# Turning x with DMAs and VectorE in five feed-forward blocks, and the identity added to the attention probabilities

## Chip, cores and metric

One core of a Trainium2 chip. The metric is the device time of one execution in microseconds; the median of three runs of the kernel before is 489.87 us (488.67 to 490.67).

## What is computed

x has shape (8, 256, 512), float32. The feed-forward part has a hidden size of 512 and an inner size of 1376; its weights are ternary times one scale.

```python
def ffn(x, w_gate, w_up, w_down):            # after a layernorm over the last axis
    xf = x / 128.0
    gate = einsum('bsh,ih->bsi', xf, w_gate)
    up = einsum('bsh,ih->bsi', xf, w_up)
    inter = silu(gate) * up
    q = trunc(clip(inter * 128, -128, 127)).astype(int8)
    down = einsum('bsi,hi->bsh', q.astype(float32), w_down)
    return trunc(clip(down * 128, -128, 127)).astype(int8)

def attn(x):                                 # x (b, c, l): a b x b softmax for each l
    q = transpose(x, (2, 0, 1))
    prob = softmax(einsum('lnc,lmc->lnm', q, q) / sqrt(c))
    return x + transpose(einsum('lnm,lmc->lnc', prob, q), (1, 2, 0))

x = x + 0.5 * ffn(layernorm(x))
x = x + attn(layernorm(x))
x = x + 0.5 * ffn(layernorm(x))
```

## The kernel before

The 2048 rows of x are 16 tiles of 128 rows, and stay in SBUF (`x_res`). Each feed-forward part (f = 0 before the attention, f = 1 behind it) goes over them in NB = 4 blocks of ST = 4 tiles, with the inner size in IT = 11 weight tiles. For each weight tile TensorE makes four sweeps of KC = 4 matmuls of 512 columns: gate and up, each with the high part of x (fp32r) and with the rest (f16). VectorE and ScalarE turn the products into integers, `q`, and 44 matmuls of the block (`down`) follow. The normalized x of the next block is transposed by TensorE between the last sweep and `down` (`turn_x`), and copied from PSUM by ScalarE (high part) and VectorE (rest). The attention works on the normalized h in 8 steps of 64 positions; VectorE and GpSimd add h itself to `x_res` (`add_h`). During f = 0 the weights are loaded a second time and checked against their ternary form.

Of the kernel before, what the change touches and what calls it, by code (L numbers as in the profile page):

```python
# [29 lines left out]
P = 128  # L30
# [12 lines left out]
class Signals:  # L43


    def __init__(self, sem, program, ternary):
# [26 lines left out]
        self.h_added = sem(f"{program}_h_added")  # L73
# [22 lines left out]
        if ternary:  # L96
            self.half_ready = sem(f"{program}_half_ready")
            self.row_max = sem(f"{program}_row_max")
            self.scales_ready = sem(f"{program}_scales_ready")
            self.down_max = sem(f"{program}_down_max")  # L100
            self.down_max_all = sem(f"{program}_down_max_all")
            self.down_scale = sem(f"{program}_down_scale")
            self.x_lo = sem(f"{program}_x_lo")
            self.sign_ready = sem(f"{program}_sign_ready")
            self.checked = sem(f"{program}_checked")
            self.worst_row = sem(f"{program}_worst_row")
            self.worst_all = sem(f"{program}_worst_all")
            self.verdict = sem(f"{program}_verdict")
# [11 lines left out]
def macaron(nc, x, w_gate, w_up, w_down, out):  # L120
# [10 lines left out]
    GR = 4  # L131
# [11 lines left out]
    CHECK0 = (IT + 1) // 2  # L143
    assert H == 512 and C % P == 0 and P % B == 0 and max(CHECK0 + IT, KC + IT, 16) <= H0

# [4 lines left out]
    with ExitStack() as ctx:  # L150
# [12 lines left out]
        xn = sb("xn", [P, ST, H], F32)  # L163

# [85 lines left out]
        zeros = sem("zeros")  # L250
# [11 lines left out]
        def at_least(eng, semaphore, value):  # L262

            if not (isinstance(value, int) and value <= 0):
                eng.wait_ge(semaphore, value)

# [24 lines left out]

        def add_h(eng, s, j, sts):

            for st in sts:
                tile = bass.ds(ST * j + st, 1)
                eng.wait_ge(s.h_done, ST * j + st + 1)
                eng.tensor_tensor(x_res[:, tile, :], x_res[:, tile, :], h_res[:, tile, :],  # L297
                                  ALU.add).then_inc(s.h_added, 1)

# [7 lines left out]
        def sync_program(m, sp):  # L307
# [42 lines left out]

            if m.ternary:
                for kind in range(3):
                    for i in range(IT):
                        load_again(kind, i)

# [6 lines left out]
            with sp.Fori(0, NB - 1) as j:  # L362
                store(j)
# [12 lines left out]
        def tensor_program(m, pe):  # L376
            s = m.s

            def turn_weight(slot):

                n = place[slot]
                i = slot % IT
                if slot >= down_slot:
                    pe.wait_ge(down_landed[i], 16 * m.loads)
                else:
                    pe.wait_ge(gate_up_landed[i], 32 * m.loads)
                at_least(pe, s.weight_ready, n - 3)
                if m.ternary and n in (2, 3):
                    pe.wait_ge(s.x_lo, n - 1)
                to = prep_bank(m, n)  # L390
                weights, one = (stage_upper, ident_bf16) if m.ternary else (stage, ident)
                for k in range(KC):
                    if slot >= down_slot:
                        dst, src, c = to[0:isz[i], k, :], weights[:, slot, P * k:P * k + isz[i]], P
                    else:
                        dst, src, c = to[:, k, 0:isz[i]], weights[0:isz[i], slot, P * k:P * k + P], isz[i]
                    last = nc.tensor.transpose(dst, src, one[0:c, 0:c])  # L397
                last.then_inc(s.turned_weight, 1)
# [5 lines left out]
            def turn_x(blk, sts=IN_ORDER):  # L404

                for n, st in enumerate(sts):
                    pe.wait_ge(s.ln_done, ST * blk + n + 1)
                    if st < 2:

                        at_least(pe, s.down_copied, ST * (blk - 2) + st + 3)  # L410
                        if isinstance(blk, int) and blk == (1 if m.ternary else 0):
                            pe.wait_ge(s.weight_ready, SLOTS)
                    else:

                        at_least(pe, s.silu_done if st == 2 else s.inter_done, blk * IT - 1)
                    to = quarters(TURN_BANKS[st])
                    for k in range(KC):
                        last = nc.tensor.transpose(to[:, k, :], xn[:, st, P * k:P * k + P], ident[:, :])  # L418
                    last.then_inc(s.turned_x, 1)
# [36 lines left out]
            def gate_up(blk, i, first):  # L456
# [8 lines left out]
                if not m.ternary:  # L465
                    sweeps = [(gate, hi), (up, hi)]
                elif first and i < 2:
                    sweeps = [(gate, hi), (up, hi), (gate, lo), (up, lo)]
                elif first:
                    sweeps = [(gate, hi), (gate, lo), (up, hi), (up, lo)]  # L470
                else:
                    sweeps = [(gate, hi), (gate, lo), (up, lo), (up, hi)]
# [20 lines left out]
            def down(blk, first):  # L493
# [13 lines left out]

                at_least(pe, s.down_copied, ST * (blk - 1) + 1)
# [34 lines left out]
            def ffn_block(f, j, first, last):  # L543
# [6 lines left out]
                if last:  # L550
                    down_of_last(f, blk)
                else:
                    turn_x(blk + 1)
                    down(blk, first)
# [22 lines left out]
            def first_scores_and_values(k, b):  # L577

                pe.wait_ge(s.grouped, CC * (k + 1))
                for c in range(CC):  # L580
# [3 lines left out]
                    if c == CC - 1:  # L584
                        last.then_inc(s.scores_ready, 1)
                    turn_value(k, b, c)
# [32 lines left out]
            def attend(k, b):  # L619

                turn_probs(k, b)
                if not (isinstance(k, int) and k == 0):
                    turn_values(k + 1, 1 - b)
                scores(k + 2, b)
                messages(k, b)
# [12 lines left out]
            first_scores_and_values(0, 0)  # L638
            first_scores_and_values(1, 1)
# [14 lines left out]
        def scalar_program(m, act):  # L654
# [18 lines left out]
            def keep_x(blk, st, n=None):  # L673

                act.wait_ge(s.turned_x, ST * blk + (st if n is None else n) + 1)
                nc.scalar.activation(m.xt[0][:, :, P * st:P * st + P], quarters(TURN_BANKS[st]),  # L676
                                     ACT.Copy, scale=X_SCALE if m.ternary else 1.0).then_inc(s.x_hi, 1)

# [101 lines left out]
            def end_of_last(f, blk):  # L780
# [6 lines left out]
                keep_down_part(f, blk, 0)  # L787
                halve_down(blk, 2)
                keep_down_part(f, blk, 1)
# [5 lines left out]
            def ffn_block(f, j, first, last):  # L795
                blk = NB * f + j
                for i in range(IT):
# [5 lines left out]
                    if last and i == IT - 1:  # L803
# [4 lines left out]
                        return  # L808
                    sign_of_inter(blk, i)
                    if m.ternary and f == 0 and not first:  # L810
                        sign_of_slot(j, i)
                if not last:
                    keep_x(blk + 1, 0)
                    keep_x(blk + 1, 1)
                keep_ints(blk, IT - 1)
                if not last:
# [46 lines left out]
            blocks(act, 0, ffn_block)  # L863
            keep_values(0, 0)
            exps(0, 0)
# [13 lines left out]
        def vector_program(m, dve):  # L879
# [19 lines left out]
            def ln_apply(blk, st, tile, n=None, part=None):  # L899
# [3 lines left out]
                at_least(dve, s.turned_x, n - ST + 1)  # L903
# [19 lines left out]
            def keep_x_rest(blk, st, n=None):  # L923
# [4 lines left out]
                                               m.xt[0][:, :, P * st:P * st + P].bitcast(F32),  # L928
                                               ALU.mult, ALU.subtract).then_inc(s.x_lo, 1)
# [57 lines left out]
            def ffn_block(f, j, first, last):  # L987
                blk = NB * f + j
                stats_at, apply_at = (3, 8) if first else (0, 6)
                for i in range(IT - 1 if last else IT):  # L990
                    if first and m.ternary and i + 1 < IT:
                        scales(i + 1)
                    if first and i == stats_at:
                        dve.wait_ge(x_landed[1], 16 * m.loads)
                    if not last and stats_at < i <= stats_at + ST:
# [20 lines left out]
                    if first and i == 5 and m.ternary:  # L1016

                        dve.wait_ge(s.down_max_all, 1)
# [5 lines left out]
                    double_inter(blk, i)  # L1024
                    if not last and i == IT - 2:
# [10 lines left out]
                if not last and m.ternary:  # L1036
                    for st in range(ST):
                        keep_x_rest(blk + 1, st)
# [16 lines left out]
            def end_of_last(f, j):  # L1055
# [37 lines left out]
                add_down(blk, 2, last_tile(2))  # L1093
                if attention_next:
                    h_add_eps(1)
                double_down_part(f, blk, 0)
                double_down_part(f, blk, 1)
                if attention_next:
                    h_stats_of_last(2)
                    h_aggregate_last(2)  # L1100
                add_down_part(f, blk, 0)
# [4 lines left out]
                if attention_next:  # L1106
# [8 lines left out]
                    for st in range(ST):  # L1115
# [69 lines left out]
            def softmax(k, b):  # L1185
# [4 lines left out]
                nc.vector.tensor_tensor(probs[b][:, :, :], probs[b][:, :, :],  # L1190
                                        inv[:, b, :].rearrange("p (g a) -> p g a", a=1).broadcast_to([P, GR, P]),
                                        ALU.mult).then_inc(s.probs_ready, 1)
# [26 lines left out]
            def attend(k, b):  # L1219
# [9 lines left out]
                if isinstance(k, int) and k == 0:  # L1229
                    add_h(nc.vector, s, NB - 1, range(ST))  # L1230
                    dve.wait_ge(s.h_added, NT)
# [32 lines left out]
            if m.ternary:  # L1264
# [3 lines left out]
                dve.wait_ge(zeros, 1)  # L1268
# [7 lines left out]
            add_h(nc.vector, s, NB - 2, range(2))  # L1276
            softmax(0, 0)
            mask_scores(1, 1)
            add_h(nc.vector, s, NB - 2, range(2, ST))
# [16 lines left out]
        def pool_program(m, pool):  # L1296
# [39 lines left out]
            if m.ternary:  # L1336
                halve_weights(range(2))
                pool.wait_ge(s.down_max, 1)
                nc.gpsimd.partition_all_reduce(down_max[:, 1:2], down_max[:, 0:1], P, RMAX).then_inc(s.down_max_all, 1)
# [8 lines left out]
            for j in range(1, NB - 1):  # L1348
                rstd_ln(j + 1)
                rstd_h(j - 1)  # L1350
                add_h(nc.gpsimd, s, j - 1, range(ST))
# [25 lines left out]
            if m.ternary:  # L1377
                pool.wait_ge(s.worst_row, 1)
                nc.gpsimd.partition_all_reduce(worst[:, 1:2], worst[:, 0:1], P, RMAX).then_inc(s.worst_all, 1)
                pool.wait_ge(s.worst_all, 1)  # L1380
# [19 lines left out]
        def pool_constants(pool):  # L1400
# [9 lines left out]
            nc.gpsimd.memset(scale_col[:, :], 0.0).then_inc(zeros, 1)  # L1410
            pool.wait_ge(constants, 2)
# [52 lines left out]
```

## Time and profile before

| | before |
|---|---|
| median of 3 runs | 489.87 us (488.67 to 490.67) |
| the profiled execution: its time, its span | 489.7 us, 487.9 us |
| TensorE (PE) busy | 469.6 us, 96% |
| VectorE (DVE) busy | 312.7 us, 64% |
| ScalarE (ACT) busy | 350.1 us, 72% |
| GpSimd (POOL) busy | 83.8 us, 17% |
| chain that ended last | PE 85%, DVE 6%, ACT 5%, issue 2%, DMA 1% |
| TensorE busy in 220 to 280 us (the attention) | 53.5 of 60 us |
| mean granted TensorE clock | 0.992 of full speed; 0.91 from 240 to 260 us |

The span is the part of the execution that the profiler's records cover. The chain of work that ended last is followed back from the last instruction, each step to what released it; its shares say which engine set the time. A busy TensorE is one with matmuls in its pipeline. The rows that carry more detail are in a section below.

### The profile page before, as it was taken

The numbers are of one execution on the slowest core, as the hardware profiler recorded it, in microseconds if no ns is written. First come the engines' busy times: TensorE is split into PE (matmuls) and PEld (weight loads), VectorE is DVE, ScalarE is ACT, GpSimd is POOL, SyncE is SP. The second block draws the span as 40 slices with busy tenths as digits, with TensorE's granted clock in tenths as the row PEclk, the third lists the DMA queues.
The fourth block names the chain that finished last, engine by engine and source line by source line (L and its number), as shares of the span: only waits on it lengthen the run. The fifth ranks groups of instructions, "written<-read, shape, count | busy, mean of one in ns | idle before, by whom it ended". The sixth has DMA issues, their size and how long they took to land.

```text
span 487.9 us, 7734 instructions
## 1 busy us (share of the span) xinstructions
PE 469.6 (96%) x2434; PEld 296.9 (61%) x2442; DVE 312.7 (64%) x650; ACT 350.1 (72%) x652; POOL 83.8 (17%) x144
## 2 busy tenths in 40 slices
PE   6999999999999999999799899999999999999994
PEld 3666646565566566656799656656565565656652
DVE  6456668777777857669987954555545645554434
ACT  3898777888787878875656456686677676776674
POOL 4332801432052302122311101000100010000000
PEclk9999999999999999999989999999999999999998
DMA  8992431221022200000000000002000200020002
GB/s 282 356 323 79 116 117 45 64 84 42 22 77 73 59 1 0 1 1 1 1 0 2 2 0 0 1 14 74 1 1 0 86 1 0 0 87 0 2 1 91
DMA packets 22468, 25.74 MB, mean 53 GB/s; under 512 B 2464, under 2 KB 12960, under 8 KB 22432
## 3 DMA queue, kind: packets, MB, share of 16 engines
q1 hardware_dynamic: 22432, 25.30, 16.4%
q8 instruction: 17, 0.28, 0.2%
q14 instruction: 19, 0.16, 0.1%
HBM read 21.10 MB, written 4.19 MB: 52 GB/s over the span
## 4 chain that ended last, share of the span: by engine, by line
PE 85%; DVE 6%; ACT 5%; issue 2%; DMA 1%; SPq 0%; ACTq 0%; DVEq 0%
PE bank L485 64%; PE bank L502 12%; PE bank L418 3%; PE bank L615 2%; PE bank L397 1%; PE bank L565 1%; DMA stage<-in_L_ffn_w_up_dram 1%; ACT stage L830 1%; DVE doubled L945 1%; ACT inter L718 1%; PE bank L592 1%; DVE x_res L297 1%; PE bank L605 1%; ACT signs L720 1%; ACT t_xhi L676 1%
## 5 line engine op out<-in xcount | busy, mean ns | idle before, releaser
L954 DVE SCALAR_TENSOR_TENSOR inter<-bank,up_scale,inter 128x512 f32<-128x512 f32 (+1 forms) x86 | 64.5, 751 | 97.5 <-PE bank L485 89.9
L945 DVE SCALAR_TENSOR_TENSOR doubled<-signs,inter 128x512 int16<-128x512 int8 (+1 forms) x116 | 80.5, 694 | 52.0 <-ACT signs L720 26.3
L485 PE MATMUL bank<-t_xhi,t_wup 128*128 128x512 f32 (+1 forms) x348 | 110.7, 439 | 0.0
L485 PE MATMUL bank<-t_xhi,t_wgate 128*128 128x512 f32 (+1 forms) x348 | 97.8, 402 | 0.8 <-ACT t_xhi L676 0.8
L693 ACT ACTIVATE signs<-inter 128x512 int8<-128x512 f32 (+1 forms) x86 | 54.0, 628 | 50.8 <-DVE inter L954 50.1
L485 PE MATMUL bank<-t_xlo,t_hgate 128*128 128x512 f16 (+1 forms) x348 | 90.2, 382 | 0.0
L485 PE MATMUL bank<-t_xlo,t_hup 128*128 128x512 f16 (+1 forms) x348 | 89.4, 379 | 0.0
L699 ACT ACTIVATE ints<-doubled 128x512 int8<-128x512 int16 (+1 forms) x116 | 72.7, 627 | 15.7 <-DVE doubled L945 15.5
L485 PEld LDWEIGHTS bank<-t_xhi,t_wup 128*128 128x128 f32 (+1 forms) x348 | 64.8, 186 | 20.4
L485 PEld LDWEIGHTS bank<-t_xhi,t_wgate 128*128 128x128 f32 (+1 forms) x348 | 63.7, 186 | 16.4 <-ACT t_xhi L676 1.1
L686 ACT ACTIVATE inter<-bank,silu_scale 128x512 f32<-128x512 f32 (+1 forms) x88 | 59.9, 681 | 19.0 <-PE bank L485 16.2
L485 PEld LDWEIGHTS bank<-t_xlo,t_hup 128*128 128x128 f16 (+1 forms) x348 | 34.2, 100 | 40.6 <-issue 1.6
L502 PE MATMUL bank<-t_wdown,stage 128*128 128x512 bf16 (+1 forms) x258 | 56.8, 379 | 0.3
L708 ACT ACTIVATE stage<-ints 128x512 bf16<-128x512 int8 (+1 forms) x86 | 54.2, 630 | 2.7
L485 PEld LDWEIGHTS bank<-t_xlo,t_hgate 128*128 128x128 f16 (+1 forms) x348 | 28.5, 101 | 43.5 <-issue 21.3
L502 PEld LDWEIGHTS bank<-t_wdown,stage 128*128 128x128 bf16 (+1 forms) x264 | 25.6, 98 | 30.1 <-ACT stage L708 0.6
L1303 POOL TENSOR_TENSOR ln_ve<-ln_mv,eps 128x1 f32<-128x1 f32 (+1 forms) x21 | 7.3, 347 | 175.0 <-DVE ln_mv L892 168.0
L718 ACT ACTIVATE inter<-bank,down_scale 128x512 f32<-128x512 f32 x30 | 20.4, 679 | 10.6 <-PE bank L502 10.4
L983 DVE SCALAR_TENSOR_TENSOR t_sign<-t_sign,scale_col,stage 128x512 int8<-128x512 int8 x33 | 24.2, 733 | 0.0
L975 DVE SCALAR_TENSOR_TENSOR x_res<-ints,x_res 128x512 int8 (+1 forms) x30 | 20.7, 689 | 4.9 <-ACT ints L699 4.7
L927 DVE SCALAR_TENSOR_TENSOR t_xlo<-bank,t_xhi 128x512 f16<-128x512 f32 x32 | 20.4, 683 | 3.2 <-ACT t_xhi L676 3.1
L885 DVE BATCH_NORM_STATS2 ln_st<-x_res 128x6 f32 (+1 forms) x28 | 18.9, 674 | 4.4 <-DMA x_res<-in_L_attn_x_dram 4.4
(104 smaller groups left out, 497.1 us busy)
## 6 DMA issues: line engine op xcount, KB each, us to landing
stage<-in_L_ffn_w_gate_dram SPq DMA_DIRECT2D x20, 256.0 KB, 5.5
stage<-in_L_ffn_w_up_dram SPq DMA_DIRECT2D x20, 256.0 KB, 3.9
stage<-in_L_ffn_w_down_dram SPq DMA_DIRECT2D x20, 256.0 KB, 4.6
out_dram<-x_res SPq DMA_DIRECT2D x15, 256.0 KB, 2.0
x_res<-in_L_attn_x_dram SPq DMA_DIRECT2D x3, 1024.0 KB, 9.5
x_res<-in_L_attn_x_dram SPq DMA_DIRECT2D x4, 256.0 KB, 3.7
stage<-in_L_ffn_w_gate_dram SPq DMA_DIRECT2D x2, 192.0 KB, 5.6
stage<-in_L_ffn_w_up_dram SPq DMA_DIRECT2D x2, 192.0 KB, 4.9
```

What stands on the lines that cost most here:

```text
L485: last = nc.tensor.matmul(to[0:isz[i], 0, :], w[:, k, P * i:P * i + isz[i]], m.xt[part][:, k, :], start=(opens and k == 0), stop=(closes a ...
L502: product = nc.tensor.matmul(bank[DOWN_BANK + st][:, 0, :], m.q[0:isz[i], i, P * st:P * st + P], m.wd[0:isz[i], i, :], start=(i == 0), sto ...
L686: nc.scalar.activation(inter[0:n, i % 2, :], bank[GATE_BANK + i % 2][0:n, 0, :], ACT.Silu, scale=silu_scale[0:n, i:i + 1] if m.ternary els ...
L693: nc.scalar.activation(signs[0:isz[i], i % 2, :], inter[0:isz[i], i % 2, :], ACT.Sign).then_inc(s.sign_done, 1)
L699: nc.scalar.activation(ints[0:n, p, :], doubled[0:n, p, :], ACT.Copy, scale=0.499).then_inc(s.int_ready, 1)
L708: nc.scalar.activation(m.q[0:isz[i], i, :], ints[0:isz[i], i % 2, :], ACT.Copy).then_inc(s.q_ready, 1)
L718: nc.scalar.activation(inter[:, p, :], y, ACT.Identity, scale=down_scale[:, 0:1] if m.ternary else 2 * ACT_SCALE)
L927: nc.vector.scalar_tensor_tensor(m.xt[1][:, :, P * st:P * st + P], quarters(TURN_BANKS[st]), X_SCALE, m.xt[0][:, :, P * st:P * st + P].bit ...
L945: nc.vector.scalar_tensor_tensor(doubled[0:n, p, :], signs[0:n, p, :], -0.5, inter[0:n, p, :], ALU.mult, ALU.add).then_inc(s.doubled, 1)
L954: nc.vector.scalar_tensor_tensor(inter[0:n, i % 2, :], bank[UP_BANK + i % 2][0:n, 0, :], up_scale[0:n, i:i + 1] if m.ternary else 2.0, int ...
L975: nc.vector.scalar_tensor_tensor(x_res[:, tile, :], ints[:, p:p + 1, :], 0.5, x_res[:, tile, :], ALU.mult, ALU.add).then_inc(s.block_done, 1)
L983: nc.vector.scalar_tensor_tensor(sign, sign, scale_col[:, bass.ds(slot, 1)], stage[:, CHECK0 + i, :], ALU.mult, ALU.not_equal, accum_out=v ...
```

## The change

- `move_x`: for the blocks 2, 3, 5, 6 and 7 of eight, 16 DMAs move the normalized x (`xn`, 1 MB) so that each group of 32 partitions holds its quarter of the columns for all row quarters. They are issued when the block's four tiles are normalized, which now starts at weight tile 4 instead of 6.
- `flip`: four VectorE transposes (blocks of 32 x 32) write the turned x back into `xn`. ScalarE (`keep_flipped_x`) and VectorE (`keep_flipped_rest`) read it from there. Column k of a chunk is now column k modulo 4, for the weights too (`k::KC`).
- TensorE leaves `turn_x` out in these blocks. `down` runs the first two tiles up to weight tile 10 before it needs the last integers.
- Sweeps: odd weight tiles start with the f16 sweeps, even ones with the fp32r sweeps; the last keeps the old order.
- Attention: `softmax` adds the identity to the probabilities, and `add_h` is gone. The first scores come before the transposes of the values; in step 0 the messages come before the next scores; masking of step 1 and two of the four last `h_apply` change places.
- Last tile: the order of a few ScalarE and VectorE operations.

```diff
+            def move_x(blk, count):
+                sp.wait_ge(s.ln_done, ST * (blk + 1))
+                for a in range(4):
+                    for c in range(4):
+                        sp.dma_start(x_quarters[32 * c:32 * c + 32, :, a, :],
+                                     xn[32 * a:32 * a + 32, :, P * c:P * c + P]).then_inc(s.x_moved, 16)
...
                     for i in range(IT):
                         load_again(kind, i)
+                        if kind and i == MOVE_AT - 1:
+                            move_x(kind + 1, kind)
...
             with sp.Fori(0, NB - 1) as j:
+                if m.ternary:
+                    move_x(NB + j + 1, 3 + j)
                 store(j)
...
                 else:
-                    sweeps = [(gate, hi), (gate, lo), (up, lo), (up, hi)]
+                    sweeps = [(gate, hi), (up, hi), (gate, lo), (up, lo)]
...
+                elif i % 2:
+                    sweeps = [(gate, lo), (up, lo), (gate, hi), (up, hi)]
+                elif i == IT - 1:
+                    sweeps = [(gate, hi), (gate, lo), (up, lo), (up, hi)]
...
+                if flips(m, first):
+                    for st in range(2):
+                        pe.wait_ge(s.down_copied, ST * (blk - 1) + st + 1)
+                        part(st, range(IT - 1))
+                    for st in range(2):
+                        part(st, [IT - 1]).then_inc(s.down_ready, 1)
+                    for st in range(2, ST):
+                        pe.wait_ge(s.down_copied, ST * (blk - 1) + st + 1)
+                        part(st, range(IT)).then_inc(s.down_ready, 1)
+                    return
...
-                    turn_x(blk + 1)
+                    if not flips(m, first):
+                        turn_x(blk + 1)
...
+            def keep_flipped_x(f, j, k):
+                if k == 0:
+                    act.wait_ge(s.up_ready, (NB * f + j + 1) * IT)
+                    act.wait_ge(s.x_flipped, ST * flipped_blocks(f, j))
+                nc.scalar.activation(m.xt[0][:, k, :], xn[:, k, :], ACT.Copy, scale=X_SCALE).then_inc(s.x_hi, 1)
...
+            def flip(f, j, st):
+                if st == 0:
+                    dve.wait_ge(s.x_moved, 256 * flipped_blocks(f, j))
+                nc.vector.transpose(xn[:, :, P * st:P * st + P].rearrange("p k (a t) -> p a k t", a=4),
+                                    x_quarters[:, st, :, :].rearrange("p a (r k) -> p a k r", k=KC)
+                                    ).then_inc(s.x_flipped, 1)
...
+                    if flips(m, first) and not last and i == IT - 1:
+                        flip(f, j, 2)
+                        flip(f, j, 3)
...
                     double_inter(blk, i)
+                    if flips(m, first) and not last and i == IT - 2:
+                        flip(f, j, 0)
+                        flip(f, j, 1)
...
             def attend(k, b):
 
                 turn_probs(k, b)
-                if not (isinstance(k, int) and k == 0):
-                    turn_values(k + 1, 1 - b)
-                scores(k + 2, b)
-                messages(k, b)
+                turn_values(k + 1, 1 - b)
+                if isinstance(k, int) and k == 0:
+                    messages(k, b)
+                    scores(k + 2, b)
+                else:
+                    scores(k + 2, b)
+                    messages(k, b)
...
-                nc.vector.tensor_tensor(probs[b][:, :, :], probs[b][:, :, :],
-                                        inv[:, b, :].rearrange("p (g a) -> p g a", a=1).broadcast_to([P, GR, P]),
-                                        ALU.mult).then_inc(s.probs_ready, 1)
+                for g in range(GR):
+                    last = nc.vector.scalar_tensor_tensor(probs[b][:, g, :], probs[b][:, g, :], inv[:, b, g:g + 1],
+                                                          ident[:, :], ALU.mult, ALU.add)
+                last.then_inc(s.probs_ready, 1)
...
-                if isinstance(k, int) and k == 0:
-                    add_h(nc.vector, s, NB - 1, range(ST))
-                    dve.wait_ge(s.h_added, NT)
                 add_messages(k, slice(0, B))
...
             mask_scores(0, 0)
-            add_h(nc.vector, s, NB - 2, range(2))
+            mask_scores(1, 1)
             softmax(0, 0)
-            mask_scores(1, 1)
-            add_h(nc.vector, s, NB - 2, range(2, ST))
+            for st in range(2, ST):
+                h_apply_last(st)
...
                 halve_down(blk, 1)
                 keep_down(blk, 2)
                 keep_down_part(f, blk, 0)
+                keep_down_part(f, blk, 1)
                 halve_down(blk, 2)
-                keep_down_part(f, blk, 1)
                 halve_down_part(f, blk, 0)
                 halve_down_part(f, blk, 1)
```

## Rows read from the trace of the kernel before

**Rows 1.** Timeline around a block's end (f = 1): start, duration in us, engine, line.
```profile
367.57 0.69 DVE L945 SCALAR_TENSOR_TENSOR doubled<-signs,inter 128x512 int16<-128x512 int8 x1 [0.31 <-ACT signs L693]
...
369.44 1.91 PE L418 MATMUL bank<-ident,xn 128*128 128x128 f32 x16
...
371.40 2.54 PE L502 MATMUL bank<-t_wdown,stage 128*128 128x512 bf16 x11
...
372.56 0.63 ACT L708 ACTIVATE stage<-ints 96x512 bf16<-96x512 int8 x1
```

**Rows 2.** The chain that ended last, in order of time, start of the attention.
```profile
239.92 3.32 DVE x_res L297 x4
...
244.01 3.21 PE bank L615 x16
...
250.79 1.79 PE bank L615 x16
```

**Rows 3.** The page's part 3: the DMA queue of the loads and stores.
```profile
q1 hardware_dynamic: 22432, 25.30, 16.4%
```

More of the change, by code:

```diff
@@ L72, in __init__ @@
         self.h_done = sem(f"{program}_h_done")
-        self.h_added = sem(f"{program}_h_added")
         self.half_inter = sem(f"{program}_half_inter")
@@ L100, in __init__ @@
             self.down_max = sem(f"{program}_down_max")
-            self.down_max_all = sem(f"{program}_down_max_all")
+            self.max_of_all = sem(f"{program}_max_of_all")
             self.down_scale = sem(f"{program}_down_scale")
             self.x_lo = sem(f"{program}_x_lo")
+            self.x_moved = sem(f"{program}_x_moved")
+            self.x_flipped = sem(f"{program}_x_flipped")
             self.sign_ready = sem(f"{program}_sign_ready")
@@ L106, in __init__ @@
             self.worst_row = sem(f"{program}_worst_row")
-            self.worst_all = sem(f"{program}_worst_all")
             self.verdict = sem(f"{program}_verdict")
@@ L143, in macaron @@
     CHECK0 = (IT + 1) // 2
+    MOVE_AT = 7
     assert H == 512 and C % P == 0 and P % B == 0 and max(CHECK0 + IT, KC + IT, 16) <= H0
@@ L163, in macaron @@
         xn = sb("xn", [P, ST, H], F32)
+        x_quarters = stage[:, SLOTS - ST:SLOTS, :].rearrange("p s (a f) -> p s a f", a=4)
         inter = sb("inter", [P, 2, H], F32)
@@ L249, in macaron @@
         constants = sem("constants")
-        zeros = sem("zeros")
         ident_made = sem("ident_made")
@@ L265, in at_least, with flips, flipped_blocks, turned_blocks @@
                 eng.wait_ge(semaphore, value)
+        def flips(m, first):
+            return m.ternary and not first
+        def flipped_blocks(f, j):
+            return j + 3 * f
+        def turned_blocks(m, blk):
+            return {0: 0, 1: 1, NB: 2}[blk] if m.ternary else blk
         def part_of(st):
@@ L290, in steps_of_attention @@
             attend(NK - 3, 1)
[L292 to L298, printed above, removed]
         def read_verdict(m, eng):
@@ L396, in turn_weight @@
                         dst, src, c = to[:, k, 0:isz[i]], weights[0:isz[i], slot, P * k:P * k + P], isz[i]
+                        if m.ternary:
+                            src = weights[0:isz[i], slot, k::KC]
                     last = nc.tensor.transpose(dst, src, one[0:c, 0:c])
@@ L417, in turn_x @@
                     for k in range(KC):
-                        last = nc.tensor.transpose(to[:, k, :], xn[:, st, P * k:P * k + P], ident[:, :])
+                        src = xn[:, st, P * k:P * k + P]
+                        if m.ternary:
+                            src = xn[:, st, k::KC]
+                        last = nc.tensor.transpose(to[:, k, :], src, ident[:, :])
                     last.then_inc(s.turned_x, 1)
@@ L575, in scores, with first_scores @@
                 last.then_inc(s.scores_ready, 1)
-            def first_scores_and_values(k, b):
+            def first_scores(k, b):
                 pe.wait_ge(s.grouped, CC * (k + 1))
@@ L583, in first_scores_and_values @@
                         last = scores_of(k, b, c, g, c == 0 and g == 0, c == CC - 1 and g == GR - 1)
-                    if c == CC - 1:
-                        last.then_inc(s.scores_ready, 1)
-                    turn_value(k, b, c)
+                last.then_inc(s.scores_ready, 1)
             def turn_value(k, b, c):
@@ L637, in tensor_program @@
             keep_clock(24)
-            first_scores_and_values(0, 0)
-            first_scores_and_values(1, 1)
+            first_scores(0, 0)
+            first_scores(1, 1)
+            turn_values(0, 0)
             steps_of_attention(pe, attend)
@@ L673, in keep_x @@
             def keep_x(blk, st, n=None):
-                act.wait_ge(s.turned_x, ST * blk + (st if n is None else n) + 1)
+                act.wait_ge(s.turned_x, ST * turned_blocks(m, blk) + (st if n is None else n) + 1)
                 nc.scalar.activation(m.xt[0][:, :, P * st:P * st + P], quarters(TURN_BANKS[st]),
                                      ACT.Copy, scale=X_SCALE if m.ternary else 1.0).then_inc(s.x_hi, 1)
+            def keep_flipped_x(f, j, k):
[3 more added lines that the diff above has]
+                nc.scalar.activation(m.xt[0][:, k, :], xn[:, k, :], ACT.Copy, scale=X_SCALE).then_inc(s.x_hi, 1)
             def silu_of_gate(blk, i):
@@ L808, in ffn_block @@
                         return
+                    if flips(m, first) and i == IT - 1:
+                        keep_flipped_x(f, j, 0)
+                        sign_of_inter(blk, i)
+                        keep_flipped_x(f, j, 1)
+                        keep_ints(blk, i)
+                        if f == 0:
+                            sign_of_slot(j, i)
+                        keep_flipped_x(f, j, 2)
+                        keep_flipped_x(f, j, 3)
+                        break
                     sign_of_inter(blk, i)
@@ L811, in ffn_block @@
                         sign_of_slot(j, i)
-                if not last:
+                if not flips(m, first):
                     keep_x(blk + 1, 0)
                     keep_x(blk + 1, 1)
-                keep_ints(blk, IT - 1)
-                if not last:
+                    keep_ints(blk, IT - 1)
                     keep_x(blk + 1, 2)
@@ L863, in scalar_program @@
             blocks(act, 0, ffn_block)
+            exps(0, 0)
             keep_values(0, 0)
-            exps(0, 0)
             steps_of_attention(act, attend)
@@ L902, in ln_apply @@
                 dve.wait_ge(s.ln_rstd, len(PARTS) * blk + (part or part_of(st)))
-                at_least(dve, s.turned_x, n - ST + 1)
+                if m.ternary:
+                    at_least(dve, s.x_lo, ST * blk)
+                else:
+                    at_least(dve, s.turned_x, n - ST + 1)
                 nc.vector.tensor_scalar(xn[:, st:st + 1, :], x_res[:, tile, :], ln_mv[:, st, 0:1],
@@ L928, in keep_x_rest, with keep_flipped_rest @@
                                                m.xt[0][:, :, P * st:P * st + P].bitcast(F32),
+                                               ALU.mult, ALU.subtract).then_inc(s.x_lo, 1)
+            def flip(f, j, st):
[4 more added lines that the diff above has]
+                                    ).then_inc(s.x_flipped, 1)
+            def keep_flipped_rest(blk, k):
+                dve.wait_ge(s.x_hi, ST * blk + k + 1)
+                nc.vector.scalar_tensor_tensor(m.xt[1][:, k, :], xn[:, k, :], X_SCALE,
+                                               m.xt[0][:, k, :].bitcast(F32),
                                                ALU.mult, ALU.subtract).then_inc(s.x_lo, 1)
@@ L988, in ffn_block @@
                 blk = NB * f + j
-                stats_at, apply_at = (3, 8) if first else (0, 6)
+                stats_at, apply_at = (3, 8) if first else (0, 4) if m.ternary else (0, 6)
                 for i in range(IT - 1 if last else IT):
@@ L1016, in ffn_block @@
                     if first and i == 5 and m.ternary:
-                        dve.wait_ge(s.down_max_all, 1)
+                        dve.wait_ge(s.max_of_all, 1)
                         nc.vector.tensor_scalar(down_scale[:, :], down_max[:, 1:2], 2 * ACT_SCALE, None,
@@ L1037, in ffn_block @@
                     for st in range(ST):
-                        keep_x_rest(blk + 1, st)
+                        if first:
+                            keep_x_rest(blk + 1, st)
+                        else:
+                            keep_flipped_rest(blk + 1, st)
                 def finish(st):
@@ L1092, in end_of_last @@
                     h_aggregate_last(1)
-                add_down(blk, 2, last_tile(2))
+                double_down_part(f, blk, 0)
                 if attention_next:
                     h_add_eps(1)
-                double_down_part(f, blk, 0)
                 double_down_part(f, blk, 1)
+                add_down(blk, 2, last_tile(2))
+                add_down_part(f, blk, 0)
                 if attention_next:
@@ L1100, in end_of_last @@
                     h_aggregate_last(2)
-                add_down_part(f, blk, 0)
                 if attention_next:
@@ L1114, in end_of_last @@
                             group_tile(k, st)
-                    for st in range(ST):
+                    for st in range(2):
                         h_apply_last(st)
@@ L1267, in vector_program @@
                 nc.vector.memset(viol[:, :], 0.0).then_inc(s.checked, 1)
-                dve.wait_ge(zeros, 1)
+                dve.wait_ge(constants, 3)
                 scales(0)
@@ L1338, in pool_program @@
                 pool.wait_ge(s.down_max, 1)
-                nc.gpsimd.partition_all_reduce(down_max[:, 1:2], down_max[:, 0:1], P, RMAX).then_inc(s.down_max_all, 1)
+                nc.gpsimd.partition_all_reduce(down_max[:, 1:2], down_max[:, 0:1], P, RMAX).then_inc(s.max_of_all, 1)
                 halve_weights(range(2, 9))
@@ L1350, in pool_program @@
                 rstd_h(j - 1)
-                add_h(nc.gpsimd, s, j - 1, range(ST))
                 if m.ternary:
@@ L1378, in pool_program @@
                 pool.wait_ge(s.worst_row, 1)
-                nc.gpsimd.partition_all_reduce(worst[:, 1:2], worst[:, 0:1], P, RMAX).then_inc(s.worst_all, 1)
-                pool.wait_ge(s.worst_all, 1)
+                nc.gpsimd.partition_all_reduce(worst[:, 1:2], worst[:, 0:1], P, RMAX).then_inc(s.max_of_all, 1)
+                pool.wait_ge(s.max_of_all, 2)
                 nc.gpsimd.tensor_copy(verdict[:, :], worst[:, 1:2]).then_inc(s.verdict, 1)
@@ L1408, in pool_constants @@
             nc.gpsimd.memset(eps[:, :], EPS).then_inc(constants, 1)
-            nc.gpsimd.memset(scale_col[:, :], 0.0).then_inc(zeros, 1)
-            pool.wait_ge(constants, 2)
+            nc.gpsimd.memset(scale_col[:, :], 0.0).then_inc(constants, 1)
+            pool.wait_ge(constants, 3)
         block = ctx.enter_context(nc.Block())
```

## The prediction

> TensorE bounds the kernel in the feed-forward blocks and has almost no idle time there; around the start of the attention it waits for VectorE instead.
>
> At a block's end it turns x in 16 transposes, 1.91 us [rows 1]. Five such turns leave it. The new path loads VectorE: four flips between its `doubled` of tile 9, which ended at 368.26, and the last intermediate. I price a flip at the 0.69 us of a 128x512 VectorE operation [rows 1], an estimate, so the intermediate starts near 371.0 instead of about 369.6. The last integers, ready at 373.19 before, come near 374.6. TensorE now has 20 down matmuls ahead of them at 0.23 us [rows 1], so it gets there near 374.1 and waits 0.5 us. That leaves about 1.3 us gained in each of the three late blocks. In the two early blocks the weight check and `h_apply` also stand before that step; there I expect 0.3 us each. Sum: about 4.5 us.
>
> Around the attention, four adds of h, 3.32 us, stood between the second softmax and message 0; the following messages took 3.21 instead of 1.79 us [rows 2], at the lower clock level. With the adds gone I expect 3.3 us, and 0.4 us of the lower clock. Adding identity in four operations makes each softmax 0.2 to 0.3 us longer, on a VectorE that stays just under TensorE's pace. The new order in the last tile gives 0.3 us twice. The sweeps by parity I count as nothing: units came every 3.6 us and I see no price for a switch of type in them.
>
> Against this stands the move: 2,048 packets of 512 bytes, at the 57 ns that a packet took on average [rows 3] about 7 us on 16 engines, with some 8 us between the last normalization and the first flip. I take off 1.5 us for late landings: 4.5 + 3.7 + 0.6 - 1.5 = 7.3 us, so 482.6 us.
>
> The strongest way to end slower: the moves land 3 us late in all five blocks (15 us of waiting against 8.8 us gained), TensorE idles at each block's end and its clock falls, which would give about 493 us.
>
> I predict 482.8 us, range 478.5 to 488.5; faster by over 0.5% 0.78, within 0.5% 0.13, slower 0.09.

## The result, and the profile after

The kernel became slower: 525.25 us (median of 4 runs, 523.25 to 528.12) against 490.27 us, a ratio of 1.073 (95% interval 1.0691 to 1.077). The prediction of 482.8 us, range 478.5 to 488.5, missed its direction.

| | before | after |
|---|---|---|
| median | 490.27 us | 525.25 us |
| the profiled execution: its time, its span | 489.7 us, 487.9 us | 528.12 us, 526.4 us |
| TensorE busy | 469.6 us, 96% | 475.8 us, 90% |
| mean granted TensorE clock | 0.992 | 0.956 |
| chain that ended last, outside TensorE | DVE 6%, ACT 5%, issue 2%, DMA 1% | SPq 9%, DVE 9%, ACT 6%, issue 4%, DMA 3% |

A new name stands in the chain of the page after: the queue of SyncE (SPq), on the line that issues the moves.

```profile
PE 67%; SPq 9%; DVE 9%; ACT 6%; issue 4%; DMA 3%; POOL 1%; DVEq 0%; ACTq 0%
PE bank L510 48%; PE bank L527 9%; SPq L360 9%; DVE xn L992 3%; PE bank L601 3%; DMA stage<-xn 2%; PE bank L649 2%; PE bank L415 1%; DVE doubled L1017 1%; PE bank L626 1%; ACT ints L744 1%; DMA stage<-in_L_ffn_w_up_dram 1%; PE bank L639 1%; ACT inter L763 1%; PE bank L439 1%
```

The waits of TensorE and of VectorE in the kernel after (waited for, us in total, times, longest):

```profile
PE bank L527 <- ACT stage L753: 33.0, 5, 8.1
...
PE bank L639 <- DVE stage L1272: 2.0, 1, 2.0
PE bank L601 <- DVE stage L1245: 1.2, 1, 1.2
```

```profile
DVE xn L992 <- DMA stage<-xn: 22.8, 5, 5.7
```

Five times, once for each block whose next x is turned the new way, TensorE waits for the last integers, 33.0 us in all; VectorE waited for the moves before that, 22.8 us in all. The chain through one such block (f = 1; start, duration, what) shows the whole path. The middle ones of the 16 DMAs are left out, as are other steps where the dots stand.

```profile
325.15 0.55 DVE xn L961
325.72 0.59 SPq L360
326.32 0.05 issue
326.37 1.45 SPq L360
327.81 0.04 issue
327.86 0.60 SPq L360
328.46 0.04 issue
328.50 0.60 SPq L360
...
335.59 0.60 SPq L360
336.19 0.04 issue
336.23 2.05 DMA stage<-xn
...
339.32 2.98 DVE xn L992 x3
...
342.39 0.63 ACT t_xhi L722
...
345.08 0.64 ACT stage L753
345.72 0.05 issue
345.76 7.86 PE bank L527 x24
```

The queue of SyncE is occupied for 0.60 us by each DMA (the second took 1.45 us), so the sixteenth is issued 10.5 us after the last normalization and lands 2.05 us later, at 338.28. VectorE had been ready since 333.92, the end of `doubled`, and waited 4.38 us for the flips' input:

```profile
333.23 0.69 DVE L1017 SCALAR_TENSOR_TENSOR doubled<-signs,inter 128x512 int16<-128x512 int8 x1 [0.81 <-ACT signs L738]
338.30 3.99 DVE L992 STREAM_TRANSPOSE xn<-stage 128x512 f32<-128x512 f32 x4 [4.38 <-DMA stage<-xn]
```

The timeline of TensorE at the same place answers to [rows 1]: the transposes are gone, but the second part of the down matmuls starts 6.22 us late. Its 24 matmuls then take 7.86 us.

```profile
335.05 4.49 PE L527 MATMUL bank<-t_wdown,stage 128*128 128x512 bf16 x20
345.76 7.86 PE L527 MATMUL bank<-t_wdown,stage 96*128 96x512 bf16 x24 [6.22 <-ACT stage L753]
```

The granted clock of TensorE explains why they take 7.86 us, as the same 24 matmuls take 5.36 us at the full clock (shown with the moves in 4 DMAs below). The same stretch by windows (length, busy time and count of each engine, granted clock, DMA share, GB/s):

```profile
335.00:340.00 5.00, 4.54 (x21) 1.88 (x20) 1.70 (x2) 0.33 (x1) 0.00 (x0) 1.00 0.27 64
340.00:345.76 5.76, 0.00 (x0) 0.00 (x1) 4.82 (x7) 3.04 (x6) 0.00 (x0) 0.85 0.00 0
345.76:353.30 7.54, 7.54 (x25) 2.93 (x25) 4.67 (x7) 5.43 (x10) 0.00 (x0) 0.66 0.19 70
```

The clock was at its full level (2.4 GHz) before the wait. During the wait and behind it, it spends part of the time at the lower one (1.2 GHz): the mean is 0.85 of full speed in the second window and 0.66 in the last.

In the attention the message matmuls that answer to [rows 2] no longer wait for adds of h. TensorE now waits 2.0 us for the first probabilities (1.4 us before), and in this execution its clock fell behind that wait: it was granted in full in the wait and at 0.64 from 251.88 to 256.66. These are the rows of the timeline of TensorE after:

```profile
251.88 1.12 PE L639 MATMUL bank<-ident,stage 128*128 128x128 f32 x4 [2.00 <-DVE stage L1272]
252.79 1.91 PE L626 MATMUL bank<-ident,stage 128*128 128x128 f32 x8
254.50 2.33 PE L649 MATMUL bank<-stage 128*128 128x128 f32 x16
```

The page's part on the DMA queue answers to [rows 3]. The moves add 80 DMAs and 11,520 packets, and the share rises from 16.4% to 19.4%. An estimate from these shares and the two spans is 31 ns for each added packet (354 us on 16 engines), so about 4.4 us for the 2,304 packets of a block on 16 engines. A flip takes 1.05 us in the mean, 1.04 us in the median.

```profile
q1 hardware_dynamic: 33952, 30.55, 19.4%
...
L992 DVE STREAM_TRANSPOSE xn<-stage 128x512 f32<-128x512 f32 x20 | 19.9, 1052 | 22.8 <-DMA stage<-xn 22.8
...
stage<-xn SPq DMA_DIRECT2D x80, 64.0 KB, 2.0
```

### The profile page after: what moved, and what is told of

The parts are those of the page before. It is cut to its first block, busy times and chain, and to the rows that moved or that the text cites. A ratio compares the mean times of both kernels' runs of the same rounds, so it can differ in the third digit from the quotient of the medians.

```text
span 526.4 us, 7661 instructions
## 1 busy us (share of the span) xinstructions
PE 475.8 (90%) x2362; PEld 295.2 (56%) x2362; DVE 329.6 (63%) x686; ACT 347.0 (66%) x652; POOL 68.1 (13%) x136
## 3 DMA queue, kind: packets, MB, share of 16 engines
q1 hardware_dynamic: 33952, 30.55, 19.4%
## 4 chain that ended last, share of the span: by engine, by line
PE 67%; SPq 9%; DVE 9%; ACT 6%; issue 4%; DMA 3%; POOL 1%; DVEq 0%; ACTq 0%
PE bank L510 48%; PE bank L527 9%; SPq L360 9%; DVE xn L992 3%; PE bank L601 3%; DMA stage<-xn 2%; PE bank L649 2%; PE bank L415 1%; DVE doubled L1017 1%; PE bank L626 1%; ACT ints L744 1%; DMA stage<-in_L_ffn_w_up_dram 1%; PE bank L639 1%; ACT inter L763 1%; PE bank L439 1%
## 5 line engine op out<-in xcount | busy, mean ns | idle before, releaser
L510 PE MATMUL bank<-t_xhi,t_wgate 128*128 128x512 f32 (+1 forms) x348 | 103.4, 418 | 0.9 <-ACT t_xhi L714 0.9
L527 PE MATMUL bank<-t_wdown,stage 128*128 128x512 bf16 (+1 forms) x264 | 71.7, 438 | 33.0 <-ACT stage L753 33.0
L510 PE MATMUL bank<-t_xhi,t_wup 128*128 128x512 f32 (+1 forms) x348 | 98.1, 403 | 0.0
L744 ACT ACTIVATE ints<-doubled 128x512 int8<-128x512 int16 (+1 forms) x116 | 72.7, 628 | 10.6 <-DVE doubled L1017 10.5
L527 PEld LDWEIGHTS bank<-t_wdown,stage 128*128 128x128 bf16 (+1 forms) x264 | 28.2, 110 | 75.2 <-ACT stage L753 35.4
L510 PEld LDWEIGHTS bank<-t_xlo,t_hgate 128*128 128x128 f16 (+1 forms) x348 | 31.4, 100 | 41.9 <-issue 11.2
L722 ACT ACTIVATE t_xhi<-xn 128x512 fp32r<-128x512 f32 x20 | 11.9, 618 | 36.2 <-DVE xn L992 36.2
L992 DVE STREAM_TRANSPOSE xn<-stage 128x512 f32<-128x512 f32 x20 | 19.9, 1052 | 22.8 <-DMA stage<-xn 22.8
```

Of the source, the lines that this page charges most:

```text
L510: last = nc.tensor.matmul(to[0:isz[i], 0, :], w[:, k, P * i:P * i + isz[i]], m.xt[part][:, k, :], start=(opens and k == 0), stop=(closes a ...
L527: product = nc.tensor.matmul(bank[DOWN_BANK + st][:, 0, :], m.q[0:isz[i], i, P * st:P * st + P], m.wd[0:isz[i], i, :], start=(i == 0), sto ...
L744: nc.scalar.activation(ints[0:n, p, :], doubled[0:n, p, :], ACT.Copy, scale=0.499).then_inc(s.int_ready, 1)
L992: nc.vector.transpose(xn[:, :, P * st:P * st + P].rearrange("p k (a t) -> p a k t", a=4), x_quarters[:, st, :, :].rearrange("p a (r k) -> ...
```

## The experiments

My theory after the two traces: the moves are late because SyncE issues 16 DMAs one after the other, the delay reaches TensorE, and its clock falls in the wait. The rivals: the loss sits in another part of the change; the flips cost it; the packets, not the issuing, take the time; the wait alone, without the clock, is the loss. The kernel before ran beside all four on the same chip: 489.43 us.

### TensorE turns x in all blocks

```diff
         def flips(m, first):
-            return m.ternary and not first
+            return False
...
                         load_again(kind, i)
-                        if kind and i == MOVE_AT - 1:
-                            move_x(kind + 1, kind)
...
-                if m.ternary:
-                    move_x(NB + j + 1, 3 + j)
                 store(j)
...
-                        if first:
-                            keep_x_rest(blk + 1, st)
-                        else:
-                            keep_flipped_rest(blk + 1, st)
+                        keep_x_rest(blk + 1, st)
```

> TensorE turns x in all blocks again; no moves and no flips; sweeps by parity, the attention, the last tile and the strided columns stay changed. If the turning by DMAs and VectorE is the whole loss, this ends at 488 to 491 us, by the two traces: 1 us for the sweeps and 0.7 us for the attention gained, 1.1 us in the first block and up to 1.5 us elsewhere lost. If the attention, the sweeps or the strided columns carry a part of the loss, it ends above 495 us.

Measured: 489.68 us (10 runs, 488.36 to 491.47), ratio to the kernel before 1.0006 (0.9988 to 1.0024). TensorE has no wait for integers left. Two blocks of f = 1 on TensorE's timeline:

```profile
319.23 9.67 PE L523 MATMUL bank<-t_wdown,stage 128*128 128x512 bf16 x44
...
370.16 9.68 PE L523 MATMUL bank<-t_wdown,stage 128*128 128x512 bf16 x44
```

The whole loss lies in the new way of turning x; the rest of the change comes to nothing measurable.

### The moves left out

```diff
             def move_x(blk, count):
                 sp.wait_ge(s.ln_done, ST * (blk + 1))
-                for a in range(4):
-                    for c in range(4):
-                        sp.dma_start(x_quarters[32 * c:32 * c + 32, :, a, :],
-                                     xn[32 * a:32 * a + 32, :, P * c:P * c + P]).then_inc(s.x_moved, 16)
...
             def flip(f, j, st):
-                if st == 0:
-                    dve.wait_ge(s.x_moved, 256 * flipped_blocks(f, j))
                 nc.vector.transpose(xn[:, :, P * st:P * st + P].rearrange("p k (a t) -> p a k t", a=4),
-                                    x_quarters[:, st, :, :].rearrange("p a (r k) -> p a k r", k=KC)
+                                    x_res[:, st, :].rearrange("p (a r k) -> p a k r", a=4, k=KC)
                                     ).then_inc(s.x_flipped, 1)
```

> The moves are left out and the flips read x_res (so x of five blocks is wrong); the four flips, their place and all else stay. If the late landing of the moves is the main cause, the five waits for them (22.8 us in all) go, the waits of TensorE for the last integers fall from 33.0 to about 10 us, and the time is 502 us or less, down to 491 us if its clock no longer falls. If the flips on VectorE alone are the cause (four of 1.04 us), over 15 us of waits stay, and the time is over 508 us.

Measured: 491.75 us (10 runs, 489.07 to 493.7), ratio 1.0043 (1.0019 to 1.0067). The wait of TensorE for integers, in this kernel:

```profile
PE bank L523 <- ACT stage L749: 10.0, 5, 2.3
```

That is the expected 10 us. The flips stay, and five waits of 1.8 to 2.3 us with them; they are not the loss of 35 us. Behind one of these waits the 24 matmuls took 7.04 us, at a mean granted clock of 0.76; behind the other four they took 5.36 us:

```profile
117.53 7.04 PE L523 MATMUL bank<-t_wdown,stage 96*128 96x512 bf16 x24 [2.31 <-ACT stage L749]
```

### The same bytes in 4 DMAs

```diff
                 for a in range(4):
-                    for c in range(4):
-                        sp.dma_start(x_quarters[32 * c:32 * c + 32, :, a, :],
-                                     xn[32 * a:32 * a + 32, :, P * c:P * c + P]).then_inc(s.x_moved, 16)
+                    sp.dma_start(x_quarters[:, :, a, :], xn[:, :, P * a:P * a + P]).then_inc(s.x_moved, 16)
...
-                    dve.wait_ge(s.x_moved, 256 * flipped_blocks(f, j))
+                    dve.wait_ge(s.x_moved, 64 * flipped_blocks(f, j))
```

> The same 1 MB and the same 2,048 packets of 512 bytes by 4 DMAs of 128 partitions instead of 16 of 32 (the quarters land in the wrong partitions, so x of five blocks is wrong). If the moves are late because the queue of SyncE needs 0.6 us for each DMA, they now land some 8 us sooner, before the flips want them, and the time is that of the kernel without moves within 1 us. If the packets themselves take the time, or the 0.6 us grow with the packets of a DMA to 2.4 us, the landing is as late as before and the time stays over 518 us.

Measured: 492.34 us (7 runs, 489.24 to 493.55), ratio 1.0053 (1.0031 to 1.0076): within 0.6 us of the kernel without moves. The moves' line in this kernel (durations min, median, max in ns), and the time to landing:

```profile
L359 SPq DMA_DIRECT2D stage<-xn x20: 599/658/1862, 101.6 to 412.4; - x20
...
DMA to landing us min/median/max: 2.6/3.3/4.0
```

A DMA with four times the packets occupies the queue for 0.66 instead of 0.60 us. Four of them are issued within 3.9 us, and the flips start straight behind `doubled`, without a wait:

```profile
308.41 3.90 SPq L359 DMA_DIRECT2D stage<-xn  x4
```

```profile
315.91 0.69 DVE L1015 SCALAR_TENSOR_TENSOR doubled<-signs,inter 128x512 int16<-128x512 int8 x1 [0.81 <-ACT signs L736]
316.52 4.04 DVE L990 STREAM_TRANSPOSE xn<-stage 128x512 f32<-128x512 f32 x4
320.49 0.70 DVE L1024 SCALAR_TENSOR_TENSOR inter<-bank,up_scale,inter 96x512 f32<-96x512 f32 x1
```

The number of DMAs, not their packets, makes the moves late. The 4 DMAs differ from the 16 in one more point: each partition's data stays in its partition, so the quarters don't reach the partitions where the flips want them. No run has 16 such DMAs, or 4 that cross partitions. The traces give no sign that the crossing slows the packets: by the same estimate from the queue's share (20.1% here) an added packet took 27 ns here and 31 ns with the 16 DMAs. Whether the crossing is a part of the 0.60 us of issuing stays open.

The timeline of TensorE in this kernel, two blocks of f = 1:

```profile
317.74 4.49 PE L525 MATMUL bank<-t_wdown,stage 128*128 128x512 bf16 x20
324.03 5.36 PE L525 MATMUL bank<-t_wdown,stage 96*128 96x512 bf16 x24 [1.80 <-ACT stage L751]
...
368.72 4.49 PE L525 MATMUL bank<-t_wdown,stage 128*128 128x512 bf16 x20
```

A block takes 368.72 - 317.74 = 50.98 us; with TensorE turning x it took 370.16 - 319.23 = 50.93 us. The same 24 matmuls take 5.36 us here, at the full clock. The profiled execution is the fastest of the seven (489.24 us, mean granted clock 0.998); the three slowest, 492.7 to 493.6 us, had a mean of 0.989 to 0.990, so in them the clock fell somewhere, and no trace shows where.

### The wait filled with matmuls

```diff
                         part(st, range(IT - 1))
+                    keep_clock(26)
                     for st in range(2):
                         part(st, [IT - 1]).then_inc(s.down_ready, 1)
```

> 26 matmuls of ident_bf16 into an idle bank stand between the down matmuls that don't need the last integers and those that do, in the five blocks, so that TensorE idles there for 0 to 2.4 us instead of 5.4 to 8.1 us; moves and flips are as late as before. If the lower clock after the wait costs some 2.3 us in each block, this gives 512 to 516 us. If the wait alone is the loss, the time stays at 523 us or more.

Measured: 511.56 us (2 runs, 510.65 and 512.47), ratio 1.0454 (1.0417 to 1.0492), 0.4 us under the 512 to 516 us that were expected if the clock costs some 2.3 us in each block. The timeline of TensorE in this kernel:

```profile
327.72 4.49 PE L527 MATMUL bank<-t_wdown,stage 128*128 128x512 bf16 x20
332.05 5.77 PE L596 MATMUL bank<-ident_bf 128*128 128x512 bf16 x26
337.66 5.35 PE L527 MATMUL bank<-t_wdown,stage 96*128 96x512 bf16 x24
```

The moves are still late (VectorE waits 20.2 us for them in all), but the 24 matmuls take 5.35 us again. So the clock costs 13.7 us (525.25 - 511.56) less about 1.8 us, some 12 us: the filler and what is left of waiting, 28.1 + 3.1 us, are a little shorter than the 33.0 us of waits that they stand for. With each kernel taken against the runs of the kernel before beside it (35.0 and 22.1 us slower) it is 11 us.

## Why the prediction was wrong

The main cause of the slowdown is the issue of the moves. The change lets 16 DMAs move the normalized x of a block and four VectorE transposes (flips) turn it, in place of 16 transposes on TensorE. Each of the 16 DMAs occupies the queue of SyncE for 0.60 us and a gap of 0.04 us follows, so the last is issued 10.5 us after x is normalized and lands 12.6 us after it, where VectorE wants the data some 8 us after it. The flips start late, by 22.8 us over five blocks. The last intermediate stands behind the flips on VectorE, the last integers behind it, and TensorE waits for those, 33.0 us in all. In the wait its clock falls to the lower level. With the same bytes in 4 DMAs instead of 16 (within their partitions, so x comes out wrong) the kernel took 492.3 us instead of 525.3 us, and with no moves at all 491.8 us. The loss adds up: 33.0 us of waits, less 9.7 us for five turns of 1.93 us that TensorE no longer makes, plus 11 to 13 us for the clock is 34 to 36 us, and against the same kernel with TensorE turning x (489.7 us) the loss is 35.6 us.

Step by step:

- **What bounds the blocks.** Said: TensorE, almost without idle time. Right, and this is why a delay on VectorE at a block's end costs its full length.
- **When the moves land.** Said: 2,048 packets at 57 ns on 16 engines, about 7 us, against 8 us available, with 1.5 us taken off for all five blocks. This is the step that failed. The sum was priced by the packets, and the packets were never the limit: with four times the packets in a DMA the queue was occupied for 0.66 us instead of 0.60 us, and the moves landed in time. What counts is the 10.5 us until the sixteenth is issued (fourteen steps of 0.64 us and one of 1.49 us) plus 2.05 us to land, 12.6 us in place of 7. The packets themselves were even cheaper than said: about 31 ns each, an estimate from the queue's share of 16.4% before and 19.4% after, so 4.4 us for a block. The trace of before had the price at hand, if not for this kind of DMA: a load of 256 KB of w_down from DRAM took the queue 0.37 us in mid-kernel and one of w_up 0.44 us at the start (medians), and 16 of those would have been 6 to 7 us before the landing time. The Trainium skill, in "DMA: Bandwidth & Descriptors", section "Rules for kernel authors", advises joining many small transfers into one, as under 64 KB most of the price is overhead; these DMAs move 64 KB each, just that size, and the runs agree with the advice: a quarter of the DMAs for the same bytes gave 33 us back.
- **The way to end slower.** Said: moves 3 us late in all five blocks, TensorE idles, its clock falls, 493 us. The mechanism was the right one, held to be unlikely, and its sizes were too small: VectorE waited 4.6 us for the moves on average, TensorE 6.6 us for the integers. Its own terms, 15 us of waiting against 8.8 us gained, give 496 us and not 493, and that is before the clock.
- **The clock.** The 24 down matmuls behind the wait took 39.6 us in all in the five blocks, where at the full level they take 5 x 5.36 = 26.8 us: 12.8 us. With the wait filled by 26 matmuls that compute nothing, and the moves as late as ever, the kernel took 511.6 us, 13.7 us less, of which some 1.8 us are waits that the filler does not stand for; so by this run 11 to 12 us of the loss are the clock's. The prediction named this fall without giving it a price. That a TensorE left idle drops from 2.4 to 1.2 GHz is what the Trainium skill tells in "TensorE: Matmul & The Clock Gate", section "What's actually happening"; the traces agree, with a mean granted clock of 0.66 behind a wait of 6.2 us. With the moves in 4 DMAs the waits left are 1.8 and 2.3 us, and in the profiled execution, the fastest of seven, the 24 matmuls took 5.36 us behind each. With the moves left out they took 7.04 us behind one of the two waits of 2.3 us, at a mean granted clock of 0.76. So the shorter waits can cost clock too: three of the seven executions with 4 DMAs took 492.7 to 493.6 us at a mean clock of 0.989 to 0.990, against 489.2 us at 0.998; where the clock fell in them no trace shows.
- **What the flips cost.** Said: 0.69 us each, leaving TensorE to wait 0.5 us in each late block, for a gain of 4.5 us in all. A flip takes 1.04 us, and with the moves in time TensorE still waits 1.8 us in a late block and 2.3 us in an early one. That is all the time that leaving out the transposes gives back (1.9 us a block): a late block takes 50.98 us so and 50.93 us with the transposes on TensorE. The whole idea was worth nothing here even with its moves in time: in the median the kernel with 4 DMAs took 492.3 us, 0.5% more than the kernel before. The step missed the flip's price (0.69 instead of 1.04 us) and so the wait (0.5 instead of 1.8 us).
- **The attention.** Said: 3.7 us gained. From the matmuls that keep the clock up to the first sweep of up it took 58.45 us before and 57.79 us after, and 56.27 us where TensorE turns x and all else is changed. The adds of h and the wait behind them went, as said; but that wait was 1.9 us where the prediction took off the 3.3 us that the adds lasted. What came back is at the front: the first probabilities reach TensorE 13.2 us after the matmuls that keep the clock up began, instead of 13.4 us, since VectorE masks the scores of both steps ahead of them and scaling them with the identity added takes 1.14 instead of 0.78 us; and as less of TensorE's work stands before them now, it waits 2.0 instead of 1.4 us. In the execution that took 57.79 us the clock fell behind that wait, to a mean of 0.64 over 4.8 us (the first message matmuls took 2.33 instead of 2.02 us); in the one that took 56.27 us it stayed at 1.00. So the gain is 0.7 to 2.2 us, by where the clock stands.
- **The sweeps by parity.** Said: nothing. From the first sweep of up to the end of the sweeps in the first late block it is 38.56 instead of 38.71 us, so about 1 us over seven blocks, an estimate. It does not shorten a block: from one block's down matmuls to the next it took 50.90 us before and 50.93 us with all but the turning of x changed, as the 16 transposes of x, now strided, took 2.09 instead of 1.91 us.
- **The last tile.** Said: 0.3 us twice. From the first down matmul to the end of the last add it is 12.61 instead of 13.00 us at the kernel's end. But the last store landed 4.1 us after its issue instead of 2.9 us, which took it back (3.6 to 3.8 us in the other kernels with the new order); why is not settled. The last three stores now stand closer together, and nothing was run on it.
- **What was left out of the sum.** The strided columns of weights and x: TensorE reached the down matmuls of the first block at 61.94 instead of 60.94 us; in four more kernels with the same columns it was 61.22 to 61.92 us, so 0.3 to 1.0 us. The weight load of a transposed x tile went from 140 to 209 ns, that of a transposed bf16 weight tile from 98 to 145 ns, and the 12 transposes of a step of weights from 0.64 to 0.68 us.

With TensorE turning x in all blocks and everything else changed, the kernel took 489.7 us, the same as before (ratio 1.0006, interval 0.9988 to 1.0024). The traces give the parts: +1.0 us in the first block, +0.1 in the rest of the early blocks, -2.2 in the attention, -0.3 in the late blocks, +0.6 at the end, together -0.8 us of span.

## What to carry to other kernels

Price a group of DMAs by two sums and take the larger: the bytes or packets on the engines, and the number of DMAs times the time that one occupies the queue that issues it, with the landing of the last behind it. Small DMAs of one queue that all must land before one operation were serial in their issue here, 10.5 us for 16, while the moves' packets took an estimated 4.4 us on the engines. Work taken from a saturated TensorE is a gain only if what replaces it does not stand ahead of TensorE's next input on another engine; here four flips of 1.04 us stood ahead of the last integers and ate all of it. And a wait on TensorE has a second price in the clock: 33.0 us of waits brought 11 to 13 us more. Issuing the moves from a second engine's queue, or placing the flips behind the last intermediate, was not tried.

## What the runs showed of the hardware

- A DMA from SBUF to SBUF with 128 packets of 512 bytes occupied the queue of SyncE for 0.60 us, one with 512 such packets for 0.66 us. A store of 256 KB to DRAM took 0.34 us and a load of 256 KB in mid-kernel 0.33 to 0.38 us (medians; at the kernel's start such loads took 0.42 to 0.92 us). I had not expected the smaller DMAs to be dearer than these; whether it is the SBUF source, the crossing of partitions or the shape that makes them so was not tried.
- A VectorE transpose of 128x512 f32 in blocks of 32, read with a stride of four elements, took 1.04 us; other VectorE operations of that size took 0.54 to 0.75 us. How much of it is the stride was not tried.
- A weight load of TensorE from f32 data with a stride of four elements took 209 ns instead of 140 ns; from bf16 data with four times its former stride it took 145 ns instead of 98 ns.
